# A reordered opening of the first mixer loop, keys by transposing, and the shared experts' weight split inside the router

## The diff under test

In the mixer, the constants per head come in one transfer, and each engine waits only for the constants it uses. The transfers of zeros are issued in the turns 1 to 7 of the loop, one or two a turn. The step sizes are computed in two parts: chunks 0 and 1 first, then turn 0 of the loop, then chunks 2 to 7. The keys by row are two transposes of the projected keys. In the loop, the DVE scan (`running`) and the exponential behind it (`decays`) stand later in a turn. The router block loads and splits the weights of the shared experts and turns and splits their first rows; the block of the shared experts starts with its matmuls.

```diff
 # mixer, SyncE
-            sp.dma_start(wsb[:], w).then_inc(s["consts_in"], 16)
-            for n in range(STEPS):
-                sp.dma_start(xts[:, n], xt[n]).then_inc(first_in[n], 16)
-            sp.dma_start(wraw[:, 0], flat(w1)).then_inc(s["raw_in0"], 16)
...
+            for n in range(FIRST):
+                load_turned(n)
+            sp.dma_start(xr[:, 0], x[0]).then_inc(xr_in[0], 16)
+            sp.dma_start(w1raw, flat(w1)).then_inc(s["raw_in0"], 16)
+            for n in range(FIRST, 4):
+                load_turned(n)
+            store_rows(0)
             load_sums(0)
             load_growth(0)
+            for n in range(4, STEPS):
+                load_turned(n)
+            sp.dma_start(w2raw, flat(w2)).then_inc(s["raw_in1"], 16)
+            sp.dma_start(xr[:, 1], x[1]).then_inc(xr_in[1], 16)
 # mixer, GpSimd
-            for n in range(ZERO_DMAS):
+            def clear(n):
                 gp.dma_start(cleared[n], zeros[:]).then_inc(zeros_done, 16)
             def body(i, k):
+                if not isinstance(i, int) or 1 <= i < STEPS:
+                    clear(2 * i - 2)
+                if not isinstance(i, int) or 1 <= i < STEPS - 1:
+                    clear(2 * i - 1)
 # mixer, TensorE
-            def keys_by_row(k):
-                for b in range(BATCH):
-                    for kd in range(KD):
-                        mm = pe.matmul(ps[:, BR, b * STATE0:(b + 1) * STATE0], xts[:, k, kd, b * P:(b + 1) * P],
-                                       wsb[:, kd, HEADS0:HEADS0 + STATE0], start=kd == 0, stop=kd == KD - 1)
+            def keys_by_row():
+                for c in range(HALF):
+                    mm = pe.transpose(ps[:, BR, c * P:(c + 1) * P], bt[:, c, :], ids[:])
                 mm.then_inc(s["br_done"], 1)
...
-            pe.wait_ge(s["consts_in"], CONSTS)
-            for n in range(STEPS):
-                pe.wait_ge(first_in[n], 16)
...
+            pe.wait_ge(s["w_in"], 16)
+            step_sizes(0)
+            project(0)
+            pe.wait_ge(s["bc_out"], 1)
+            products()
             pe.wait_ge(s["masks_in"], MASKS)
...
+            keys_by_row()
+            sums_of(0)
+            step_sizes(1)
+            body(0, 0)
+            sums_of(1)
+            pe.wait_ge(s["dec_ready"], 4)
+            pe.wait_ge(s["rows_out"], 4)
             pe.wait_ge(s["w_lo"], 2)
-            turns(pe, body)
+            turns_after(pe, body)
 # mixer, VectorE
             def body(i, k):
-                if ahead:
-                    running(i + 1)
                 if has_ssd(i):
                     mixed(i, k)
...
                 if ahead:
+                    running(i + 1)
                     queries(i + 1)
                     keys(i + 1)
...
+            queries(0)
+            keys(0)
...
+            body(0, 0)
             ve.wait_ge(s["w2_hi"], 1)
+            ve.tensor_tensor(flat(w2s[:, 1]), w2raw, flat(w2s[:, 0]).bitcast(F32), ALU.subtract).then_inc(s["w_lo"], 1)
+            step_sizes(1)
+            turns_after(ve, body)
 # router, ScalarE
+                if i < NCH:
+                    act.wait_ge(raw_in[i % 2], 16 * (i // 2 + 1))
+                    act.activation(swhlf[:, 0, i * CC:(i + 1) * CC], raw[:, i % 2], ACT.Copy).then_inc(s["raw_hi"], 1)
 # router, VectorE
+            V.tensor_copy(sxhl[:, 0, 0], ps[:, T:T + KD, :]).then_inc(s["xhi_ready"], 1)
...
+            for n in range(NCH):
+                ve.wait_ge(s["raw_hi"], n + 1)
+                cols = slice(n * CC, (n + 1) * CC)
+                V.tensor_tensor(swhlf[:, 1, cols], raw[:, n % 2], swhlf[:, 0, cols].bitcast(F32), ALU.subtract).then_inc(s["raw_lo"], 1)
             ve.wait_ge(s["logits_done"], STEPS)
 # shared experts, GpSimd (the loads on SyncE and the copies on ScalarE go likewise)
             gp.wait_ge(zeros_done, 16 * ZERO_DMAS)
-            for n in range(NCH):
-                gp.wait_ge(s["raw_hi"], n + 1)
-                cols = slice(n * CC, (n + 1) * CC)
-                gp.tensor_tensor(whlf[:, 1, cols], raw[:, n % 2], whlf[:, 0, cols].bitcast(F32), ALU.subtract).then_inc(s["raw_lo"], 1)
```

More of the change, by code:

```diff
@@ L128, in is_turn, with phase_mixer @@
     return isinstance(j, int) and 2 * j + k == n
-def phase_mixer(nc, x, xt, w, dtb, alog, dskip, masks, w1, b1, w2, b2, later, ident, x2, xg, zeros_done, arow, drow):
+def phase_mixer(nc, x, xt, w, per_head, masks, w1, b1, w2, b2, later, ident, x2, xg, zeros_done, arow, drow):
     NB = BATCH * HEADS0
@@ L137, in phase_mixer @@
     WN = KD * MT * P
-    SW = HALF * D
+    FIRST = 2
     with ExitStack() as ctx:
@@ L234, in turns, with turns_after @@
             body(0, 0)
+            turns_after(eng, body)
+        def turns_after(eng, body):
             body(1, 1)
@@ L246, in _, with load_turned @@
             prime(sp, [s["out_ready"], s["stored"]])
-            sp.dma_start(wsb[:], w).then_inc(s["consts_in"], 16)
-            for n in range(STEPS):
+            sp.dma_start(wsb[:], w).then_inc(s["w_in"], 16)
+            def load_turned(n):
                 sp.dma_start(xts[:, n], xt[n]).then_inc(first_in[n], 16)
-            sp.dma_start(wraw[:, 0], flat(w1)).then_inc(s["raw_in0"], 16)
-            sp.dma_start(wraw[:, 1], flat(w2)).then_inc(s["raw_in1"], 16)
-            for k in range(2):
-                sp.dma_start(xr[:, k], x[k]).then_inc(xr_in[k], 16)
             def load_sums(n):
@@ L286, in body @@
                     sp.dma_start(xr[:, k], x[i + 2]).then_inc(xr_in[k], 16)
+                    if isinstance(i, int) and i == 0:
+                        store_rows(1)
+                    sp.wait_ge(s["s_ready"], i + 2)
+                    load_sums(i + 2)
                     sp.wait_ge(s["cs_ready"], i + 2)
@@ L451, in _ @@
-            mm.then_inc(s["proj"], 1)
-            pe.wait_ge(s["masks_in"], MASKS)
[L453 to L459, removed]
@@ L460, in _, with step_sizes @@
-            pe.wait_ge(s["rows_out"], 1)
-            pe.transpose(ps[0:STEPS * NB, O + 1, P:2 * P], dec[:, 0].rearrange("p c n -> p (c n)"), ids[:]).then_inc(s["rows_turned"], 1)
+            def step_sizes(part):
+                for n in range(parts[part].start, parts[part].stop):
+                    pe.wait_ge(first_in[n], 16)
+                    for b in range(BATCH):
+                        for kd in range(KD):
+                            at = (n * BATCH + b) * HEADS0
+                            mm = pe.matmul(ps[:, H + part, at:at + HEADS0], xts[:, n, kd, b * P:(b + 1) * P], wsb[:, kd, 0:HEADS0],
+                                           start=kd == 0, stop=kd == KD - 1)
+                mm.then_inc(s["proj"], 1)
@@ new lines, in sums_of @@
+            def sums_of(part):
+                af = a[:, parts[part]].rearrange("p c n -> p (c n)")
+                n_rows = NB * (parts[part].stop - parts[part].start)
+                pe.wait_ge(s["a_ready"], part + 1)
+                pe.transpose(ps[0:n_rows, O + 1, 0:P], af, ids[:]).then_inc(s["rows_turned"], 1)
+                for n, mask in enumerate((tri, strict, ones)):
+                    mm = pe.matmul(ps[:, O, n * n_rows:(n + 1) * n_rows], mask[:], af, start=True, stop=True)
+                mm.then_inc(s["cum_ready"], 1)
+                pe.wait_ge(s["dec_ready"], 2 * part + 1)
+                pe.wait_ge(s["rows_out"], 2 * part + 1)
+                pe.transpose(ps[0:n_rows, O + 1, P:2 * P], dec[:, 0, parts[part]].rearrange("p c n -> p (c n)"), ids[:]).then_inc(s["rows_turned"], 1)
@@ L465, in _ @@
         @block.scalar
         def _(act):
[L467 to L471, removed]
@@ L472, in _ @@
-            for dst, src in consts:
-                act.dma_start(dst, src).then_inc(s["consts_in"], 16)
-            for dst, src in ((ids[:], ident), (b1s[:], b1), (b2s[:], b2.partition_broadcast(P))):
+            act.dma_start(heads[:], per_head.partition_broadcast(P)).then_inc(s["heads_in"], 16)
+            for dst, src in ((ids[:], ident), (tri[:], masks[0]), (strict[:], masks[1]), (ones[:], masks[2])):
                 act.dma_start(dst, src).then_inc(s["masks_in"], 16)
+            act.dma_start(after[:], later).then_inc(s["later_in"], 16)
@@ L477, in evacuate @@
+            for dst, src in ((b1s[:], b1), (b2s[:], b2.partition_broadcast(P))):
+                act.dma_start(dst, src).then_inc(s["bias_in"], 16)
             def evacuate():
@@ L534, in body, with softplus @@
                         apply_fed(i)
+                    if m == 4 and ahead:
+                        decays(i + 1)
                     if m in (5, 6) and has_ssd(i):
                         turned_high(i, k, m - 5)
-            act.wait_ge(s["consts_in"], CONSTS)
-            act.activation(neg[:], nega[:], ACT.Exp).then_inc(s["nega_done"], 1)
+            def softplus(part):
+                lgf = [lg[:, n, parts[part]].rearrange("p c n -> p (c n)") for n in range(4)]
+                act.wait_ge(s["na_ready"], part + 1)
```

(138 more changed lines are left out.)

113 lines of the change are left out of this document (52 added, 61 removed).

## The program it belongs to

```python
# layer 0, mixer (2 heads of 128, state 64), then a feed-forward of width 1024
dtBC = x @ W_xproj.T                       # (b, T, 2 + 64 + 64)
dt = softplus(dtBC[..., :2] + dt_bias)     # step sizes
A  = -exp(A_log) * dt
Y_diag = einsum('bclhn,bcshn,bhcls,bcshp->bclhp', C, B, exp(segsum(A)), X*dt)
Y_off  = einsum('bclhn,bchpn,bhcl->bclhp', C, states, exp(cumsum(A)))
x = layernorm(x + (Y_diag + Y_off) + x * D)
x = layernorm(x + gelu(x @ w1 + b1) @ w2 + b2)
# layer 1: random-feature attention (not touched), then a mixture of experts
out = sum(ffn(x, shared_i) for i in range(2))        # every token
top2 = softmax(top_k(x @ router_w.T + bias, 2))      # 8 routed experts
out += sum(top2[e] * ffn(x, expert_e))
x = layernorm(x + out)
```

## The kernel as it stood

| | |
|---|---|
| median of 3 executions | 1754.32 us |
| profiled execution, its own time | 1752.45 us |
| its span in the profile | 1750.8 us |
| TensorE (PE) busy over the span | 1442.3 us, 82% |
| VectorE (DVE) busy | 933.3 us, 53% |
| ScalarE (ACT) busy | 675.4 us, 39% |
| GpSimd (POOL) busy | 522.0 us, 30% |
| first matmul | at 41.07 us |
| mean DMA share from 10 to 41 us | 1.03 to 1.02 of the 16 engines, 413 to 419 GB/s |
| granted TensorE clock, 41 to 60 us / 60 to 92 us / 162 to 200 us | 0.70 / 0.50 / 1.00 |

### One profiled run, no edit

The page is one execution under the profiler, slowest core; times in us unless marked ns, Lnnn a source line. Parts: engine busy times, 40 slices in busy tenths (PEclk is TensorE's granted clock), DMA queues, the critical chain, the costliest instruction groups (busy, mean ns, idle before and its releaser), DMA issues. The chain is left out here.

```text
span 1750.8 us, 34766 instructions
## 1 busy us (share of the span) xinstructions
PE 1442.3 (82%) x12416; PEld 1251.3 (71%) x12416; DVE 933.3 (53%) x2169; ACT 675.4 (39%) x1243; POOL 522.0 (30%) x401
## 2 busy tenths in 40 slices
PE   0759999942997987988988548999997999999980
PEld 0648888841775765665766546888886999999980
DVE  0187677434676666676575132444443555555545
ACT  0136566431343343443433113222222555555541
POOL 2004434421133433424310016123110344444440
PEclk9569999985899989979988558999998999999995
DMA  9121220021012312312200319222113888888866
GB/s 375 72 98 49 89 68 19 25 77 60 13 62 73 120 60 76 118 49 92 84 25 26 103 59 361 73 77 70 48 52 75 253 234 232 234 237 240 235 157 197
DMA packets 109049, 204.34 MB, mean 117 GB/s; under 512 B 19632, under 2 KB 82608, under 8 KB 102704
## 3 DMA queue, kind: packets, MB, share of 16 engines
q1 hardware_dynamic: 79360, 143.94, 25.2%
q0 software_dynamic: 23088, 54.31, 10.8%
q10 hardware_dynamic: 6528, 5.13, 1.0%
HBM read 144.79 MB, written 58.55 MB: 116 GB/s over the span
## 5 line engine op out<-in xcount | busy, mean ns | idle before, releaser
L1919 PE MATMUL e_ps<-e_xhl,e_whl 128*128 128x256 f32 x1872 | 249.2, 283 | 3.3 <-DMA e_whl<-wlo 3.0
L1919 PEld LDWEIGHTS e_ps<-e_xhl,e_whl 128*128 128x128 f32 x1872 | 233.9, 190 | 3.9 <-issue 3.9
L1650 PE MATMUL d_ps<-d_xhl,d_whl 128*128 128x512 f32 x768 | 192.7, 401 | 12.9 <-DVE d_g L1714 7.6
L1650 PEld LDWEIGHTS d_ps<-d_xhl,d_whl 128*128 128x128 f32 x768 | 143.9, 193 | 42.8 <-DVE d_g L1714 8.1
L1816 POOL DMA_INDIRECT xs<-e_y,e_slot_id x78 | 122.5, 1571 | 84.4 <-ACT e_y L1846 69.8
L1899 PE MATMUL e_ps<-e_whl,e_ghl 128*128 128x256 f32 x936 | 137.7, 282 | 0.5 <-DVE e_ghl L1994 0.5
L1131 ACT ACTIVATE c_qf<-c_cf,c_fc 128x512 f32<-128x512 f32 x64 | 46.2, 721 | 230.6 <-DVE c_cf L1253 230.6
L311 POOL TENSOR_TENSOR b_hhl<-b_h,b_hhl 128x512 fp32r<-128x512 f32 x64 | 85.5, 1337 | 152.6 <-ACT b_hhl L523 87.4
L1982 DVE TENSOR_TENSOR e_g<-e_ps,e_act_h 128x256 f32<-128x256 f32 x156 | 66.2, 425 | 114.2 <-ACT e_act_h L1860 114.0
L1899 PEld LDWEIGHTS e_ps<-e_whl,e_ghl 128*128 128x128 f32 x936 | 120.5, 188 | 0.7 <-ACT e_ghl L1870 0.7
L1714 DVE TENSOR_TENSOR d_g<-d_ps,d_act_h 128x512 f32<-128x512 f32 x64 | 44.2, 690 | 130.5 <-PE d_ps L1650 109.6
(11 more groups left out here) (300 smaller groups left out, 2740.5 us busy)
## 6 DMA issues: line engine op xcount, KB each, us to landing
e_whl<-wlo SPq DMA_DIRECT2D x39, 1024.0 KB, 5.1
e_whl<-wlo SPq DMA_DIRECT2D x39, 512.0 KB
c_eraw<-in_expert_w POOLq DMA_DIRECT2D x24, 512.0 KB, 4.7
wlo<-c_elo POOLq DMA_DIRECT2D x24, 512.0 KB, 3.0
wall<-in_expert_w SPq DMA_DIRECT2D x8, 1536.0 KB, 22.3
xg<-b_zeros POOLq DMA_DIRECT2D x13, 780.0 KB, 27.7
e_xr<-xg SPq DMA_DIRECT2D x39, 260.0 KB, 3.7
b_xts<-in_x_t SPq DMA_DIRECT2D x14, 512.0 KB, 5.5
```

The costliest lines, as they stand in the source:

```text
L1650: mm = pe.matmul(ps[:, H + 2 * (m % 2) + w, :], whl[:, wp, e, lo:lo + P], xhl[:, k, xp, kd, :], start=q == 0, stop=q == 3 * KD - 1)
L1919: mm = pe.matmul(ps[:, H + m, w * SLOT:(w + 1) * SLOT], whl[:, k, wp, lo:lo + P], xhl[:, k, xp, kd, :], start=q == 0, stop=q == 3 * KD - 1)
```

## Expected

The prediction took the opening as bound first by transfers, then by a serial chain. From 1754.3 us it took 40 (opening), 5 (loop) and 18 (shared experts), added 1 (router): 1692 us, range 1676 to 1710.

## On the chip

Run time went down by 3.2%.

Four executions of the changed kernel took 1696.01 to 1702.12 us, median 1700.41, beside four of the kernel before with a median of 1755.86. The ratio is 0.9682, 95% interval 0.9656 to 0.9708: 55 us less. The profiled execution took 1699.87 us (span 1698.3).

The account below looks back on a forecast made before the run.

Parts of the forecast that it names:

- The opening: Mixer before turn 1: zeros gone, first matmul near 8 us, turn 0 near 45, turn 1 near 79; 40 us less.
- The loop: Mixer's loop: two transposes for keys by row save some 9 us of TensorE, DVE takes part back; 5 us less.
- The way to end slower that the forecast named: Loop and opening: turns wait for later scan, zeros collide with loads, preamble reaches 50 us; 1762 us; slower 0.02.
- The shared experts: Shared experts' block: matmuls start 11 us earlier and lose most of the 7.6 us stall; 18 us less.
- The router: Router block: ScalarE and DVE mostly idle, so the split pieces may cost it 1 us.

## Review

### Why the prediction came near, and which step missed

The main causes of the measured 55 us are two. The opening of the mixer is shorter, so that its second turn starts 41.8 us earlier (77.07 us, before 118.82), and the block of the shared experts takes 20 us less, since its weights are split in the router. With the router and shared experts alone as before, the kernel took 1718.2 us and not 1700.4, by the ratios 21 us more.

- **The opening, forecast 40 us, was 41.8.** The forecast had the first matmul near 8 us (6.89), turn 0 near 45 because the small matmuls of six chunks stand ahead of it on TensorE (44.05, and those matmuls end there, 7.4 us after the mixing weights of its chunk were ready), and 12 to 14 us for the second computation of step sizes and the second weight split (33.0 - 20.4 = 12.6). That last match is in part luck: with the scan alone put back to the head of a turn the stretch was 2.5 us shorter, so the new work itself is about 10 us, and the rest is the scan's new place, which the forecast had charged to the loop. The two halves of the opening can be told apart, and they add up. Turn 1 started at 118.8 us in the kernel before, at 103.2 with the zeros alone moved, at 92.0 with all but the zeros changed, and at 77.1 with both. Moving the zeros gives 15 to 16 us at this point (in the medians of whole executions 13 and 9 us, the second from executions that spread over 10 us). The finer waits, the single transfer per head, the new order of the loads, the transposes and the computation in two parts give the other 26 to 27. Of these only the transposes were tried alone: without them turn 1 started 5.0 us later. How the rest divides is open. The forecast said that all constants queued behind the zeros. That was part of it: with the zeros moved alone, the first matmul still waited until 25.6 us for four transfers of 1 KB that took 17 us (their median) to land.
- **The loop, forecast 5 us less, took 3 us more. This step missed.** It said that two transposes in place of 16 matmuls save 9 us over seven chunks and that VectorE takes part of it back through the later scan. The saving was there: with the keys projected from x again a full turn took 34.75 us instead of 33.1, and the kernel about 9 us longer. But the taker was not the scan: with the scan put back alone a full turn stayed at 33.1 us. It was the exponential, which the change moved on ScalarE from the first of a turn's eight slots to the fifth (slot 4), and which the forecast left out. Put back too, it brought the turn to 32.2 us; the whole kernel became 3 us shorter by it, which the intervals do not set apart from no gain, as turn 1 grew by 3.3 us. Moved, it leaves its place at the head of the turn empty, so ScalarE finishes a tile of the feed-forward sooner and a second subtraction of GpSimd falls into VectorE's norm of the mixed rows, where an operation of 0.16 us takes 1.21 us; the rows of the feed-forward come 1.1 us later and TensorE waits 1.5 us for them, before 0.4. At slot 4 itself the exponential and its two table loads (1.28 + 1.06 + 1.28 us) stand ahead of ScalarE's work for the next tiles, and TensorE waits another 0.4 us for GpSimd's remainder. How the 0.95 us divide between the two was not tried.
- **Even with scan and exponential both put back a turn was 0.45 us shorter than in the kernel before (32.17 and 32.62 us), while the TensorE work saved is 1.45 us.** So what the transposes save depends on the rest: 0.45 us a turn with the old places, 1.6 with the new ones. The transposes read the projected keys only after ScalarE has copied them out, and TensorE waited 0.8 us for that. Projected from x the keys needed no copy. That this wait takes the rest is read from the trace; no run isolates it.
- **The zeros in the turns cost nothing that was measured**: full turns took 33.1 us with or without them, and 32.6 in the kernel before with or without them. The way to end slower that the forecast named, in which they collide with the loads of each chunk, did not come. (It leaned on VectorE being busy for 77% of a full turn; that is the share of a stretch of 38 us, and over a turn it is 24.3 of 32.6 us, 75%.)
- **The shared experts, forecast 18 us, gave 20.** The stall of 7.6 us went as a whole. From the block's first transfer to its first matmul of this kind it took 2.2 us and not 11.9, which gives 9.7 (the forecast had 11; the block's own transfer of the identity came last). The forecast had no term for the third part: the 36 matmuls behind it took 10.3 us and not 13.1, at a granted clock of 0.82 and not 0.63 to 0.65, which is 2.8 us. TensorE no longer stands still among them. With the split put back they took 13.3 us again.
- **The router, forecast 1 us slower, shows no loss from the split**: 63.9 us with it and 63.9 with the split put back alone. The kernel before had 61.7, but the eight traces spread from 61.5 to 63.9 whether the split is in the router or not.
- **What no term covered.** Attention, whose code is untouched, took 594.5 us in the changed kernel's trace and 591.2 in that of before; over the eight kernels traced it took 590.2 to 594.6. This is scatter, 3.3 us against the change in this pair; the router's 2.2 us are of the same kind. With 0.7 us from the routed experts on, they are why the difference of the two traces at the end, 52.5 us, is below 41.8 - 3.0 + 20.0 = 58.8.

The sum, 1692 us, missed the median by 8 us. The loop's term is of that size, 3 us more in place of 5 less. That the rest comes to about nothing is luck: the opening and the shared experts gave 4 us more than forecast, while attention, the router and the routed experts took 5 us more than forecast, which is scatter between executions.

VectorE's slow operation agrees with the Trainium skill, "SBUF — State Buffer", section "Who interferes with whom": a VectorE instruction with two SBUF inputs contends with a GpSimd instruction that reads SBUF, the pair of ports that the two share is an exclusive lock, and the order of issue decides who is blocked. Here the operation of 0.16 us starts 0.07 us behind a subtraction of 1.27 us and ends with it.

### What to carry to other kernels

Ahead of the first matmul, let each engine wait only for what it uses, put many small constants into one transfer, and keep bulk transfers that nobody needs yet behind them. The runs here separate the last of these from the others, and the two gains add up. Weights that a later block must prepare belong in the idle engines of the block before it. When an operation is moved within a tuned loop, ask not only what waits for it but what its old place held back on its engine: taking work out of ScalarE's slot here sent another engine's work into a chain of small operations that others wait for.

### What the runs showed of the hardware

- Transfers take long out of proportion to their bytes when they are issued behind others on busy transfer engines: 1 KB spread over 128 partitions took 12 to 17 us to land with 7.5 MB beside it and 18 to 31 us with the zeros too. In the changed kernel all constants per head, 9 KB in one transfer that is issued first, took 4.0 us; no run separates being one transfer from being first. The Trainium skill, "DMA: Bandwidth & Descriptors", section "Queues, rings and completion order", has each transfer engine take turns between its queues by packet. The trace agrees as far as that the small transfers did not wait for all the zeros (the first matmul, which needed them, ran at 41.07 us, and by 45 us 9.13 of the 10.1 MB had been moved), and still waited longer with them there.
- Two of the transfers of zeros in a turn raised its DMA share from 0.22 to 0.33 and moved no full turn of the loop (turns 2 to 6) by 0.1 us.
- A VectorE operation of 4 elements a partition, 0.16 us long by itself, took 1.05 to 1.29 us when it met a GpSimd subtraction. The full turns read in five traces had one or two of these each. What they cost depends on who waits: where one moved ahead of the rows that TensorE waits for, these came 1.1 us later. An operation with one input (L89 in the run with the scan alone put back) was seen at 1.27 us as well.
- A block of untouched code differed by up to 4.4 us of some 592 between traces, and the router by 2.4 of some 63, so a term of 3 us can't be read from one pair of traces. The full turns of the loop, mostly within 0.3 us of each other, can carry a difference of 0.5.
